# Gated-attention layer with FFN on eight cores: W_o as seven block products in a pass of its own

### What is the reference?

```python
mu, var = mean(x), var(x)                                  # x: [8, 4096, 1024]
normed = (x - mu) * rsqrt(var + 1e-5) * norm_g + norm_b
v, gate = split(silu(normed @ W_h + b_h))                  # 2048 columns each
qk = silu(normed @ W_qk + b_qk)                            # 128 columns
quad_q, lin_q, quad_k, lin_k = qk[..., None, :] * qk_gamma + qk_beta
# groups of 256 tokens
attn = square(relu(quad_q @ quad_k.T / 256 + rel_pos_bias))
lin_kv = (lin_k.T @ v summed over all groups) / n
out = gate * (attn @ v + lin_q @ lin_kv)                   # [4096, 2048]
a = out @ W_o + b_o + x                                    # W_o: 2048 x 1024
x = layernorm(x + a)
h = relu(x @ W1 + b1)                                      # 4096 wide
x = layernorm(x + h @ W2 + b2)
```

### What was edited?

W_o leaves the loop over blocks. In the attention each pair of gated tiles is written as four quarters of 128 by 256 and two sums of quarters, five of the resulting 256-column pieces are stored to DRAM (`gt_sp`), and the loop goes on with the next block. Behind the attention a pass of 16 steps runs W_o: each step takes 256 tokens by 1024 columns as seven products of 8 matmuls. The pieces of a block come back from DRAM into two buffers, two more sums are made on VectorE for each block, and the sums of W_o's blocks are made on GpSimd during the attention. The float32 ring has 8 tiles; b_o, halved, is added to x on GpSimd. The sum before the layer norm is what is stored in float32; the second FFN matrix's phase normalises it on ScalarE and adds b2 on GpSimd when it reads it back. The W1 blocks are loaded in another order: 3 to 5 near the end of the pass, 6 to 14 behind its last product. In the diff `cp` and `ca` are the counts of products and of additions at which a step's product or addition is done.

```diff
...
+    gt_sp = dtmp("gt_sp", [NB, 128, 8 * 1280], BF16)
...
-        def load_xr(t):
-            i, n = ring(t, 4)
-            if n:
-                wt(sy, d_x2o[i], 16 * n)
-            sy.dma_start(out=xr[:, i * 1024:(i + 1) * 1024], in_=x_h[t * 128:(t + 1) * 128, :]).then_inc(d_xr[i], 16)
+                load_v(0)
+
+        def load_xr(g):
+            if g >= 4:
+                sy.wait_ge(d_pre[g % 4], 32 * (g // 4))
+                sy.wait_ge(S["s_x2bf"], 2 * (g - 4) + 2)
+            for j in range(2):
+                t = tile2(2 * g + j)
+                sy.dma_start(out=xr[(2 * g + j) % 8][:], in_=x_h[t * 128:(t + 1) * 128, :]).then_inc(d_xr[g % 4], 16)
...
+        def store_gated(m):
+            b, j = divmod(m, 8)
+            i = m % 4
+            sy.wait_ge(S["s_gss"], m + 1)
+            sy.dma_start(out=gt_sp[b, :, j * 1280:(j + 1) * 1280], in_=gst[:, i * 1536:i * 1536 + 1280]).then_inc(d_gst[i], 16)
+
+        def load_gr(b):
+            if b == 0:
+                wt(sy, "s_g", 16 * 6)
+            elif b == 1:
+                sy.wait_ge(S["s_g"], 16 * NB)
+            else:
+                wt(sy, "s_cp", cp(2 * b - 3, 4))
+            for i in range(4):
+                wt(sy, d_gst[i], 32 * (b + 1))
+            for h in range(2):
+                sy.dma_start(out=gr[b % 2][:, h * 5120:(h + 1) * 5120],
+                             in_=gt_sp[b, :, h * 5120:(h + 1) * 5120]).then_inc(d_gr[b % 2], 16)
+
+        def store_pre(s):
+            g, j = divmod(s, 2)
+            t = tile2(s)
+            if j == 0:
+                wt(sy, "s_ca", ca(g, 6))
+            else:
+                wt(sy, "s_ca", ca(g, 7))
+            sy.dma_start(out=x2_sp[t * 128:(t + 1) * 128, :], in_=xr[s % 8][:]).then_inc(d_pre[g % 4], 16)
+
+        def store_x2b(s):
+            i, t = s % 4, tile2(s)
+            sy.wait_ge(S["s_x2bf"], s + 1)
+            sy.dma_start(out=x2b_sp[t * 128:(t + 1) * 128, :], in_=x2bf[:, i * 1024:(i + 1) * 1024]).then_inc(d_x2bo[s // 2 % 2], 16)
...
+        for m in range(64):
+            store_gated(m)
+            if m % 8 == 7 and m < 48:
+                b = m // 8
+                sy.wait_ge(S["s_q"], 16 * b + 16)
+                load_v(b + 2)
+                load_heads(b + 2)
+            if m == 49:
+                load_gr(0)
+            if m == 56:
+                sy.wait_ge(S["s_q"], 16 * 7)
+                load_xr(0)
+                load_xr(1)
+
+
+        sy.wait_ge(S["s_q"], 16 * NB)
         sy.wait_ge(S["s_gat"], 16 * NB)
-        sy.wait_ge(S["s_wo"], 8 * NB)
+        sy.wait_ge(S["s_g"], 16 * NB)
+        load_xr(2)
+        load_xr(3)
+        load_gr(1)
+        for g in range(17):
+            if g:
+                store_pre(2 * g - 2)
+                store_x2b(2 * g - 2)
+                store_pre(2 * g - 1)
+                if g + 3 < 16:
+                    load_xr(g + 3)
+                if g % 2 == 0 and g // 2 + 1 < NB:
+                    load_gr(g // 2 + 1)
+                store_x2b(2 * g - 1)
+            if 6 <= g < 10:
+                load_xs(0, g - 6)
...
+        def plus_bo(s):
+            g, i = s // 2, s % 8
+            gp.wait_ge(d_xr[g % 4], 32 * (g // 4 + 1))
+            gp.tensor_tensor(xr[i][:], xr[i][:], bo[:], ALU.add).then_inc(S["s_xbo"], 1)
+
+        for k in range(4):
+            sums_wo(k)
+        for k in range(4, 8):
+            wt(gp, "s_g", 16 * (k - 3))
+            load_wo(k)
+        gp.wait_ge(d_bo, 16)
+        gp.tensor_scalar(bo[:], bo[:], 0.5, None, ALU.mult).then_inc(S["s_boh"], 1)
+        for k in range(4, 8):
+            sums_wo(k)
+        for i in range(3):
+            wt(gp, d_vst[i], 16 * ((31 - i) // 3 + 1))
+        load_w1(2)
+        gp.wait_ge(S["s_boh"], 1)
+        for s in range(4):
+            plus_bo(s)
+        gp.wait_ge(S["s_q"], 16 * NB)
+        for k in range(2):
+            load_w1(k)
+        for g in range(17):
+            for s in range(2 * g - 1, 2 * g + 1):
+                if 0 <= s < NT:
+                    rs_chain(gp, NT + s)
+            if g + 2 < 16:
+                plus_bo(2 * g + 4)
+                plus_bo(2 * g + 5)
+            if g in (4, 6, 8):
+                sums_w1(g // 2 - 2)
+            if g == 14:
+                gp.wait_ge(S["s_cp"], cp(13, 4))
+                for k in range(3, 6):
                     load_w1(k)
-            if b == NB - 1:
-                for k in range(4):
...
+        gp.wait_ge(S["s_cp"], 112)
+        for k in range(6, 15):
             load_w1(k)
+        sums_w1(3)
+        gp.wait_ge(d_pre[3], 32 * 4)
+        gp.wait_ge(S["s_x2bf"], NT)
+        load_w1(15)
...
+        def plus_b2(g):
+            for j in range(2):
+                x_ = x3[(2 * g + j) % 8]
+                gp.wait_ge(S["s_x3n"], 2 * g + j + 1)
+                gp.tensor_tensor(x_[:, 0:512], x_[:, 0:512], b2[0][:], ALU.add)
+                gp.tensor_tensor(x_[:, 512:1024], x_[:, 512:1024], b2[1][:], ALU.add).then_inc(S["s_x3b"], 1)
...
-        def wo_mm(t, h):
-            b, i = divmod(t, 4)
...
+        for n in range(NU):
+            b, e = divmod(n, 16)
+            gate_mm(b, e)
+            if n == 0:
+                for u in range(NU - LAG, NU):
+                    linkv_unit(u)
+            if n >= 2:
+                quad_mm(n - 2)
+            if e in (8, 11) and b + 1 < NB:
+                sim(2 * b + 2 + e // 11)
+        quad_mm(NU - 2)
+        quad_mm(NU - 1)
+
+
+        def prod_o(bank, n, qa, qb, first, last_):
+            b, i = divmod(n, 2)
+            for k in range(8):
+                if n == 0:
+                    te.wait_ge(S["s_wos"], 4 * k + 4)
+                if qa < 5:
+                    o_ = k * 1280 + qa * 256 + i * 128
+                    a = gr[b % 2][:, o_:o_ + 128]
+                else:
+                    o_ = k * 256 + i * 128
+                    a = (gs2, gs4)[qa - 5][b % 2][:, o_:o_ + 128]
+                mm = te.matmul(bank[:], a, wo[k][:, qb * 512:(qb + 1) * 512],
+                               start=(first and k == 0), stop=(last_ and k == 7), skip_group_check=True)
+            mm.then_inc(S["s_cp"], 1)
+
+        for n in range(16):
+            A, B, C, D = pb[2 + n % 2], pb[6 + n % 2], pb[4 + n % 2], pb[n % 2]
             if n == 0:
                 te.wait_ge(S["s_gsi"], 16 * NB)
                 te.wait_ge(S["s_gat"], 16 * NB)
                 te.wait_ge(S["s_att"], 2 * NB)
                 te.wait_ge(S["s_nfa"], NT)
+                te.wait_ge(S["s_nfd"], NT)
                 te.wait_ge(S["s_lkt"], NB)
+            if n % 2 == 0:
+                te.wait_ge(d_gr[n // 2 % 2], 32 * (n // 4 + 1))
+            if n >= 2:
+                wt(te, "s_ca", ca(n - 2, 7))
+            prod_o(A, n, 0, 0, True, False)
+            prod_o(B, n, 1, 1, True, True)
+            if n:
+                wt(te, "s_ca", ca(n - 1, 5))
+                prod_o(pb[2 + (n - 1) % 2], n - 1, 2, 6, False, True)
+            if n % 2 == 0:
+                te.wait_ge(S["s_gsum"], n + 2)
+            wt(te, "s_ca", ca(n, 0))
+            prod_o(A, n, 5, 5, False, False)
+            prod_o(C, n, 3, 4, True, True)
+            prod_o(D, n, 6, 2, True, True)
+            wt(te, "s_ca", ca(n, 2))
+            prod_o(A, n, 4, 3, False, False)
+        wt(te, "s_ca", ca(15, 5))
+        prod_o(pb[3], 15, 2, 6, False, True)
...
+        def x2_bf16(s):
+            g, k = s // 2, ln_col(NT + s)
+            sc.wait_ge(S["s_nm"], NT + s + 1)
+            wt(sc, d_x2bo[g % 2], 32 * (g // 2))
+            if s == 0:
+                sc.wait_ge(S["s_gat"], 16 * NB)
+            sc.activation(x2bf[:, (s % 4) * 1024:(s % 4 + 1) * 1024], xr[s % 8][:], AF.Identity,
...
+        for s in range(NT - 1):
+            x2_bf16(s)
...
+        for g in range(16):
+            sc.wait_ge(d_x2r[g % 4], 32 * (g // 4 + 1))
+            for j in range(2):
+                k = ln_col(NT + place2(tile3(g, j)))
+                x_ = x3[(2 * g + j) % 8]
+                sc.activation(x_[:], x_[:], AF.Identity, bias=nmr[:, k:k + 1],
+                              scale=rstd[:, k:k + 1]).then_inc(S["s_x3n"], 1)
...
-        def product(b, e):
-            n = 16 * b + e
+        def product(n):
+            b, e = divmod(n, 16)
+            m, r = n // 2, e % 2
+            o_ = (m % 4) * 1536
             ve.wait_ge(S["s_q"], n + 1)
             ve.wait_ge(S["s_gsi"], n + 1)
-            ve.tensor_tensor(gated[:, e * 512:(e + 1) * 512], pb[n % 2][:],
-                             gate[:, (n % 3) * 512:(n % 3 + 1) * 512], ALU.mult).then_inc(S["s_gat"], 1)
...
+            if r == 0:
+                wt(ve, d_gst[m % 4], 16 * (m // 4))
+            dst = bass.AP(gst, o_ + 256 * r, [[4 * 1536, 128], [256 if r else 1280, 2], [1, 256]])
+            ve.tensor_tensor(dst, pb[n % 2][:], gate[:, (n % 3) * 512:(n % 3 + 1) * 512], ALU.mult).then_inc(S["s_gat"], 1)
+            if r:
+                q = lambda i: gst[:, o_ + 256 * i:o_ + 256 * i + 256]
```

(146 more changed lines are left out.)

268 lines of the change are left out of this document (100 added, 168 removed).

### Where does the old version spend its time?

One profiled execution on the slowest core, in us unless ns is written; L12 is line 12 of the kernel. 1 busy time (PEld: TensorE's weight loads), 2 busy tenths in 40 slices (PEclk: granted clock), 3 DMA queues, 4 the chain that ended last, 5 costly groups with the idle time before them and its releaser, 6 DMA issues.

```text
span 1686.7 us, 24454 instructions; the slowest of 8 cores (1671.8 to 1686.7 us)
## 1 busy us (share of the span) xinstructions
PE 1596.0 (95%) x7653; PEld 756.3 (45%) x7808; DVE 858.7 (51%) x1347; ACT 434.8 (26%) x683; POOL 435.2 (26%) x560
## 2 busy tenths in 40 slices
PE   1599999999999999999999999999899999999997
PEld 0244444444544545545544444444344444444443
DVE  1556546435445445455455544445445665565555
ACT  1344434431221322222214434444342000000000
POOL 2423234102131130230648600000484111111111
PEclk9799999999999999999999999999999999999999
DMA  9448763332342242363466568586667445544551
GB/s 182 135 127 183 200 160 119 113 140 103 116 151 85 100 151 102 129 172 125 150 140 149 137 128 160 124 177 138 178 178 240 148 156 200 191 148 161 199 175 50
DMA packets 158907, 249.65 MB, mean 148 GB/s; under 512 B 40512, under 2 KB 110144, under 8 KB 157248
## 3 DMA queue, kind: packets, MB, share of 16 engines
q1 hardware_dynamic: 154384, 218.46, 40.7%
q0 software_dynamic: 4400, 29.63, 11.1%
HBM read 173.87 MB, written 103.81 MB: 165 GB/s over the span
## 4 chain that ended last, share of the span: by engine, by line
PE 89%; DMA 6%; DVE 2%; issue 2%; POOL 1%; ACT 1%; SPq 0%; POOLq 0%; DVEq 0%; ACTq 0%; another core or an unknown queue 0%
PE pb L767 22%; PE pb L717 22%; PE pb L691 13%; PE pb L657 13%; PE pb L595 10%; PE pb L679 3%; DMA v_sp<-vst 2%; DMA xt<-x 2%; PE pb L673 2%; PE pb L605 1%; PE pb L576 1%; DMA h_sp<-h1st 1%; PE pb L565 1%; ACT nfm L800 0%; POOL n L463 0%
## 5 line engine op out<-in xcount | busy, mean ns | idle before, releaser
L717 PE MATMUL pb<-xs,w1s 128*128 128x512 bf16 x1756 | 392.6, 383 | 14.2 <-DVE xs L984 9.1
L767 PE MATMUL pb<-w2s,hg 128*128 128x512 bf16 x1756 | 385.8, 379 | 2.5 <-DVE x L1080 0.6
L717 PEld LDWEIGHTS pb<-xs,w1s 128*128 128x128 bf16 x1792 | 176.2, 99 | 230.4 <-issue 24.9
L767 PEld LDWEIGHTS pb<-w2s,hg 128*128 128x128 bf16 x1792 | 175.3, 98 | 212.9 <-issue 1.8
L595 PE MATMUL pb<-wvs,nfm 128*128 128x512 bf16 x999 | 246.7, 388 | 1.6 <-issue 0.2
L657 PE MATMUL pb<-nfm,wgs 128*128 128x512 bf16 x992 | 237.1, 379 | 1.7
L691 PE MATMUL pb<-wos,gated 128*128 128x512 bf16 x1004 | 223.2, 379 | 1.1
L236 POOL TENSOR_SCALAR veps<-mv 128x1 f32<-128x1 f32 x96 | 21.8, 228 | 719.8 <-DVE mv L231 718.3
L950 DVE TENSOR_TENSOR gated<-pb,gate 128x512 bf16<-128x512 f32 x128 | 88.2, 691 | 147.0 <-PE pb L679 90.1
L942 DVE TENSOR_TENSOR vtmp<-pb,bvs 128x512 f32<-128x512 f32 x128 | 88.5, 692 | 132.1 <-PE pb L595 122.6
L595 PEld LDWEIGHTS pb<-wvs,nfm 128*128 128x128 bf16 x1024 | 100.7, 100 | 118.6 <-issue 15.4
(11 more groups left out here) (68 smaller groups left out, 1316.7 us busy)
## 6 DMA issues: line engine op xcount, KB each, us to landing
h_sp<-h1st SPq DMA_DIRECT2D x32, 1024.0 KB, 7.4
hg<-h_sp SPq DMA_DIRECT2D x64, 512.0 KB, 6.9
xt<-x SPq DMA_DIRECT2D x32, 512.0 KB, 5.6
v_sp<-vst SPq DMA_DIRECT2D x32, 512.0 KB, 6.2
vb<-v_sp SPq DMA_DIRECT2D x32, 512.0 KB, 6.1
xr<-x SPq DMA_DIRECT2D x32, 512.0 KB, 6.7
x_sp<-xr SPq DMA_DIRECT2D x32, 512.0 KB, 3.1
x<-x_sp SPq DMA_DIRECT2D x32, 512.0 KB, 9.0
```

What stands on the lines that cost most here:

```text
L717: mm = te.matmul(bank[:], a[:, qa * 512 + c * 128:qa * 512 + (c + 1) * 128], x[:, qb * 2048 + c * 512:qb * 2048 + (c + 1) * 512], start=(f ...
L767: mm = te.matmul(bank[:], h[:, k * 128:(k + 1) * 128], w2[k][:, qb * 512:(qb + 1) * 512], start=(first and k == 0), stop=(last_ and k == 1 ...
```

### How long did it take before?

| | |
|---|---|
| median, lowest, highest of 3 runs | 1688.21, 1687.36, 1992.85 us |
| profiled execution | 1688.59 us, span of its slowest core 1686.7 us |
| spans of the 8 cores | 1671.8 to 1686.7 us |
| busy: PE, DVE, ACT, POOL | 95%, 51%, 26%, 26% of the span |
| chain of work that ended last | PE 89%, DMA 6%, DVE 2% |
| the same chain by line, W_o (L691) | 13% |
| DMA | 249.65 MB, mean 148 GB/s |

### What happened to the run time?

New time over old: 1.019, so slower.

The kernel became slower: 1.019 times the time before, interval [1.017, 1.022]. The runs that count took 1717.8, 1720.8 and 1722.7 us against about 1688; others of both kernels, in which one die ran at a lower clock, are left out.

The account below looks back on a forecast made before the run. TensorE was taken to bound the stage before the change, DMA the new pass. The sum was 1688 - 28 (matmuls) + 20 to 32 (DMA's pace) + 10 (entry and exit), near 1690 us, range 1662 to 1722.

Parts of the forecast that it names:

- The saving: W_o's pass: 896 matmuls replace 1024, 193 us if fed, removing about 28 us, 1.7% of the time.
- DMA sets the pace: W_o's pass: 7.9 MB per block of 512 tokens, 325 GB/s, makes DMA set its pace, about 210 to 225 us.
- requests only 12 us ahead: W_o's pass: the next block's pieces can be asked for only about 12 us before they are needed.
- The entry: Start of W_o's pass: some 5 us added, where the second block's pieces wait for the attention to end.
- The exit: End of W_o's pass: some 5 us added, where W1 blocks 6 to 14 load.
- The sum: Whole kernel: 1688 - 28 + 20 to 32 + 10, put near 1690 us.
- The strongest way to end slower: W_o's pass: late requests stall each of seven blocks 8 to 10 us more, plus entry and exit stalls: about 1740 us.

### Why was the prediction right, and too low?

The prediction held that the change saves 28 us of matmuls and gives them back to DMA: 1690 us, within 1662 to 1722. The kernel took about 1720, 1.9% more than before: inside the range, near its upper end, with one of three runs at 1722.7. The main cause of the loss is the DMA that the change puts into the pass, the reload of the gated products (the pieces) above all, on one in-order queue: with the reload left out the pass fell from 232.9 to 206.6 us and the kernel to 1694.8 us. The second cause is the first FFN matrix, which became 20 us longer.

**The saving.** "896 matmuls at 0.215 us, 193 us if fed." The size was right. W_o had taken 219 us (530.9 us of attention with W_o less 311.7 without), and the pass without its reload takes 207, some 12 of them small waits, most for VectorE. The saving was never more than 26 us.

**DMA sets the pace.** Right in kind, mis-sized: the term was 210 to 225 us and measured 233, of which 25 are waits for the pieces, 5 for VectorE's additions, and about 8 are left. These lie, as far as the windows of core 4 show, in stretches where the granted clock had fallen to 0.79 to 0.97 after TensorE had waited. The clock's loss had no term in the sum. Nor was DMA full: its share in the pass was 0.80.

**Why the pieces come late.** The prediction gave two reasons as one, the rate of DMA and requests only 12 us ahead. The 12 us were misread: in the first block that is reloaded in the pass the buffer was free 19 us before TensorE was ready for the pieces, but the request went out only 10 us before, and in all six blocks TensorE went on 11.2 to 12.7 us after the request (core 4). What held the request back was SyncE's DMA queue, which issues stores, x loads and the reload in order and stood 91 us of the pass for landed stores.

With the same bytes and the reload on ScalarE's queue the wait fell from 25.0 to 3.7 us (core 4) and the pass by 12 us; the rest went to VectorE's sums, which fell beside GpSimd's additions (TensorE's waits for VectorE rose from 5.3 to 18.4 us). An earlier request on the same queue gained nothing (29.1 us of waits, pass 238.2 us): the store behind 2.6 MB of pieces landed late, and the x load and the next requests with it. So it is a loop, store, landing, x load, reload, that DMA has to get round in 24 us. Bytes count by way of the landings: 14.7 MB less of float32 stores, with the order unchanged, took the queue's wait for landed stores from 91.0 to 52.7 us and TensorE's wait from 25.0 to 12.9 us, and shortened the pass by 16 us, though the pieces came no sooner after their requests (11.3 to 13.3 us). How the 26 us divide between rate and order isn't settled, since the small stores freed the queue too and moving the queue also moved the x tiles.

The Trainium skill, "DMA: Bandwidth & Descriptors", section "Queues, rings and completion order", says that each DMA engine takes turns between the queues that have work. The run with the reload on a second queue fits this, though no trace shows the turns: the pieces, asked for sooner, landed in about the same time (median 11.9 us, 10.7 in the changed kernel), and on the first queue x tiles and float32 stores took a little longer to land (6.1 and 8.0 us, 5.6 and 7.6 in the changed kernel).

**The entry.** 5 us were allowed; the wait was 3.7 us.

**The exit.** This step failed: 5 us were allowed, and the first FFN matrix became 20 us longer, 17 of them in its first quarter. Ten W1 loads, which the pass's buffers keep out until it ends, run beside the first stores of results; the first store's landing held VectorE for 14.75 us and TensorE for 9.4, where before the change VectorE's longest wait for such a store was 3.6 us (core 4). With these loads and their sums moved out of the phase's start the first quarter fell from 115.7 to 102.6 us; the run does not part loads from sums, but the wait it removed is one for a store. But pacing the loads made the kernel 1732.3 us, and spreading them over the phase cost 12 us in the next two quarters: nothing was gained in the whole. Before the change only four W1 loads were issued in the phase. The 4 us of the second FFN matrix had no term and no experiment; the layer norm and b2 that it now makes while reading are the likely reason, only argued. The 7 us gained at the start had no term either: before the change four cores took 342 to 345 us up to the first gate matmul and four 352 to 354, after it all took 340 to 344; why is open.

**The sum.** The terms as written add up to 1690 to 1702 us, and the forecast took the low end; a pass of 210 to 225 us is also 17 to 32 us over 193, not 20 to 32. Measured: 14 + 20 + 4 - 7 = 31 us of span, where the prediction had 2 for the whole. That it stayed inside the range is in part luck: without the 7 us at the start, which nothing in it foresaw, it would have ended above. The strongest way to end slower that it named, a stall at each block, is what happened, at 0.4 to 6.5 us a block and not 8 to 10; the other half came from the exit. And the reload alone does not decide: with it left out the kernel still took 1.003 times [1.002, 1.005] the time before, the attention and the pass being 12.6 us shorter and the first FFN matrix 25 us longer.

### What carries over to other kernels?

Before splitting a stage off so that its input goes through DRAM, add up all its transfers per step and follow the longest loop of request, landing and next request through its queue: at 325 GB/s wanted and a DMA share of 0.8, TensorE already waited 25 us here. Moving a request forward in an in-order queue only moved the wait to what stood behind it (29.1 us); leaving bytes out (12.9 us) or using another queue (3.7 us) is what shortened it. And count what the stage's buffers keep from being loaded: with the W1 blocks that could no longer come early the next phase lost 20 us, and 13 of them came back to its first quarter when the loads were moved out of its start.

### What did the runs show of the hardware?

VectorE and GpSimd excluded each other. In the run with the reload on ScalarE's queue GpSimd's additions of b_o fell beside VectorE's sums of pieces. Alone, the sum of two 128x2048 bf16 tiles takes 1.23 us on VectorE and the float32 addition 2.36 us on GpSimd; where they overlapped, two sums and two additions ended in turn, 2.96 and 3.18 us for the sums, 5.63 us for the two additions together. The Trainium skill, "SBUF — State Buffer", section "Who interferes with whom", calls the port pair that the two share an exclusive lock. The timeline agrees: the first sum began 0.47 us after the first addition, which had 1.89 us left, and took 1.73 us longer than alone.

With all eight cores running, short slices of the pass moved up to 431 GB/s on core 4 while its mean was 269 (the DMA view of 680 to 850 us, in 40 slices):

```profile
GB/s 289 134 358 131 179 373 346 335 162 354 105 146 431 326 333 160 394 68 289 418 318 334 189 238 318 96 398 407 348 142 291 339 81 283 409 393 151 243 368 71
```

The Trainium skill, "HBM Reference", section "Specifications (TRN2)", gives about 358 GB/s as a core's share when both cores of a pair are active. Slices of 4.25 us exceed it here, so that figure bounds no single burst, and the mean of 269 stays below it. Whether the other core of the pair was moving as much in the same slices is not shown.

A transpose in the DMA was slower beside weight loads. In the changed kernel the four at the start of the first FFN matrix landed in 7.4 us (median, core 4); with W1 loads paced beside them it was 17.5 us.
